# One row of a spectral-attention block, rescheduled: inverse transform behind the first v product, other buffer order, final products behind the last tile, v factor on GpSimd

**Profiler page.** The page is one execution under the profiler, slowest core; times in us unless marked ns, Lnnn a source line. Parts: engine busy times, 40 slices in busy tenths (PEclk is TensorE's granted clock), DMA queues, the critical chain, the costliest instruction groups (busy, mean ns, idle before and its releaser), DMA issues.

```text
span 12137.1 us, 447980 instructions
## 1 busy us (share of the span) xinstructions
PE 9809.0 (81%) x177420; PEld 6941.3 (57%) x177420; DVE 9689.1 (80%) x16014; ACT 6755.8 (56%) x11762; POOL 5508.5 (45%) x4371
## 2 busy tenths in 40 slices
PE   1108999988888888788888887888888878888887
PEld 1105555546666666566666665666666656666665
DVE  7877777768888888688888886888888868888887
ACT  1103333336666666566666665666666656666665
POOL 0000000015565655456565654565565546565655
PEclk9999999989999999899999998999999989999999
DMA  7872333234555555455555554555555445555554
GB/s 298 316 281 72 88 87 87 87 72 84 96 91 95 90 95 92 75 91 93 94 92 95 91 96 70 96 89 96 91 93 94 86 81 91 96 91 96 90 97 83
DMA packets 1561921, 1274.94 MB, mean 105 GB/s; under 512 B 47709, under 2 KB 1474136, under 8 KB 1545304
## 3 DMA queue, kind: packets, MB, share of 16 engines
q1 hardware_dynamic: 1561604, 1271.87, 49.6%
q10 hardware_dynamic: 200, 1.29, 0.0%
HBM read 937.44 MB, written 335.54 MB: 105 GB/s over the span
## 4 chain that ended last, share of the span: by engine, by line
PE 37%; DVE 21%; issue 11%; ACT 6%; POOL 1%; DMA 1%; DVEq 1%; SPq 1%; ACTq 0%; POOLq 0%
PE banks L1155 20%; DVE hidden_lo L1372 6%; PE banks L1190 6%; PE banks L1215 5%; PE banks L1147 5%; ACT hidden_hi L1277 4%; DVE ot L1367 4%; DVE prod L1379 3%; DVE var L1350 2%; DVE u_sum L1341 2%; DVE d L1345 2%; ACT kspec L1283 1%; DVE y L1357 1%; PE banks L1204 1%; DVEq L913 1%
## 5 line engine op out<-in xcount | busy, mean ns | idle before, releaser
L1155 PE MATMUL banks<-hidden_lo,G_hi 101*128 101x64 f16 x36864 | 3542.2, 195 | 583.7 <-DVE hidden_lo L1372 352.6
L1155 PEld LDWEIGHTS banks<-hidden_lo,G_hi 101*128 101x128 f16 x36864 | 3349.8, 103 | 1060.4 <-DVE hidden_lo L1372 559.7
L1155 PE MATMUL banks<-hidden_hi,G_lo 101*128 101x64 f16 x36864 | 3527.8, 194 | 14.4 <-issue 14.4
L1155 PE MATMUL banks<-hidden_hi,G_hi 101*128 101x64 f16 x36864 | 3526.5, 194 | 0.0
L1155 PEld LDWEIGHTS banks<-hidden_hi,G_hi 101*128 101x128 f16 x36864 | 3356.8, 103 | 163.4 <-issue 163.4
L1155 PEld LDWEIGHTS banks<-hidden_hi,G_lo 101*128 101x128 f16 x36864 | 3356.4, 103 | 2.9 <-issue 2.9
L1372 DVE SCALAR_TENSOR_TENSOR hidden_lo<-banks,hidden_hi 100x576 f16<-100x576 f32 x4096 | 3020.0, 753 | 393.6 <-ACT hidden_hi L1277 382.8
L1277 ACT ACTIVATE hidden_hi<-banks 100x576 f16<-100x576 f32 x4096 | 2577.4, 649 | 775.4 <-PE banks L1147 770.5
L1009 POOL TENSOR_SCALAR band<-raw,in_a_cur 113x258 f32<-113x258 f32 x2560 | 2347.0, 940 | 241.6 <-DMA raw<-in_x_dram 123.4
L1147 PE MATMUL banks<-hid_cur_hi,wins_lo 49*128 49x144 f16 x16384 | 1729.0, 229 | 627.5 <-DVE d L1345 278.8
L1033 POOL TENSOR_SCALAR xa<-xa,a_cur,c_cur 128x2048 f32<-128x2048 f32 x256 | 525.2, 2052 | 3541.7 <-DMA xa<-in_x_dram 3541.7
(11 more groups left out here) (202 smaller groups left out, 16891.9 us busy)
## 6 DMA issues: line engine op xcount, KB each, us to landing
xs<-in_x_dram SPq DMA_DIRECT2D x128, 2048.0 KB, 7.4
xa<-in_x_dram SPq DMA_DIRECT2D x512, 512.0 KB, 9.1
out_dram<-ot SPq DMA_DIRECT2D x512, 512.0 KB, 6.0
raw<-in_x_dram SPq DMA_DIRECT2D x496, 481.9 KB, 7.1
mixed<-local_scratch SPq DMA_DIRECT2D x512, 128.0 KB, 8.4
xl<-in_x_dram SPq DMA_DIRECT2D x192, 224.0 KB, 2.8
local_scratch<-y SPq DMA_DIRECT2D x192, 192.0 KB, 2.1
xl<-in_x_dram SPq DMA_DIRECT2D x128, 256.0 KB, 3.0
```

Of the source, the lines that this page charges most:

```text
L1155: last = nc.tensor.matmul(to, G[g][:, ch, columns], hidden[h][:, o, :], start=n == 0, stop=n == 2)
```

**Timings so far.**

| what | value |
|---|---|
| time, median of 3 runs | 12155.73 us (12137.32 to 12163.81) |
| profiled execution: its time, its span | 12139.01 us, 12137.1 us |
| granted TensorE clock, mean of the span | 0.982 |
| PE / DVE / ACT / POOL busy, share of the span | 81% / 80% / 56% / 45% |
| chain that ended last, by engine | PE 37%, DVE 21%, issue 11%, ACT 6%, POOL 1%, DMA 1% |
| s tiles, low halves: DVE L1372 x4096 | 3020.0 us, mean 753 ns |
| s tiles, high halves: ACT L1277 x4096 | 2577.4 us, mean 649 ns |
| final products: PE L1215 x2048 | 1162.8 us, mean 652 ns |
| copies of v: ACT L1290 x1536 | 906.7 us, mean 590 ns |

**Task.**

```python
def fsas(x, hid_w, hid_b, dw_w, dw_b, ln_w, ln_b, out_w, out_b):   # PS = 8
    hidden = conv1x1(x, hid_w, hid_b)                              # 48 -> 144 channels
    dw = conv_general_dilated(hidden, dw_w, 3x3, depthwise) + dw_b
    q, k, v = jnp.split(dw, 3, axis=1)
    out = irfft2(rfft2(patch(q)) * rfft2(patch(k)), s=(PS, PS))    # per 8x8 patch
    out = channel_layernorm(out, ln_w, ln_b)                       # over 48 channels
    return conv1x1(v * out, out_w, out_b)
# x + last_conv1x1(concat(local branch of 16 channels, fsas(...)))
```

**Change tried.** On TensorE the three inverse transforms all stand behind v0, ahead of v1 and v2. The tiles take the pairs of banks in the order 2, 4, 0, and the waits of tiles 1 and 2 change places with it. The final product f1 moves from behind s11 to behind s12, f2 from behind s13 to behind s15, where f3 stands; the sums on VectorE move to behind s13 and s15. The product with v moves from VectorE to GpSimd, and two of VectorE's four window steps move from v0 to q3 and q4. GpSimd scales the next band ahead of the residual instead of behind it.

```diff
@@ -917,12 +917,12 @@
             eng.wait_ge(fin_dve, count + FIN0)
 
         BLOCKS = [f"s{m}" for m in range(NS1)] + [f"q{q}" for q in range(NQK)] + [f"v{r}" for r in range(NV)]
-        PLAN = {"s2": ["t0"], "s4": ["t1"], "s6": ["t2"], "s8": ["t3"], "s10": ["f0"], "s11": ["f1"], "s13": ["f2"],
-                "s15": ["f3"], "v0": ["o0"], "v1": ["o1"], "v2": ["o2"]}
+        PLAN = {"s2": ["t0"], "s4": ["t1"], "s6": ["t2"], "s8": ["t3"], "s10": ["f0"], "s12": ["f1"],
+                "s15": ["f2", "f3"], "v0": ["o0", "o1", "o2"]}
         PLAN_ACT = {"s0": ["c0"], "s2": ["x0"], "s3": ["c1"], "s4": ["x1"], "s5": ["r0"], "s6": ["x2"], "s7": ["r1"],
                     "s8": ["x3"], "q0": ["w0"], "q2": ["w1"], "q3": ["w2"], "q4": ["w3"]}
-        PLAN_DVE = {"s3": ["e0"], "s5": ["e1"], "s11": ["f0"], "s12": ["f1"], "s14": ["f2"],
-                    "q0": ["f3"], "q1": ["y0"], "q2": ["y1"], "v0": ["w0", "w1", "w2", "w3"], "v1": ["a0"],
+        PLAN_DVE = {"s3": ["e0"], "s5": ["e1"], "s11": ["f0"], "s13": ["f1"],
+                    "s15": ["f2", "f3"], "q3": ["w0"], "q4": ["w1"], "v0": ["w2", "w3"], "v1": ["a0"],
                     "v2": ["b0", "a1", "b1"]}
 
         def rows_of_batch(eng, b, row):
...
@@ -973,7 +973,7 @@
 
         def s1_slot(m):
 
-            return (2, 0, 4)[m % 3]
+            return (2, 4, 0)[m % 3]
 
         def rows_of_image(tensor, b, j, h):
 
...
@@ -997,7 +997,7 @@
                 nc.gpsimd.memset(raw[0:NF + 1, :, 0:1], 0.0).then_inc(m_set, 1)
                 nc.gpsimd.memset(raw[LO:LO + NF + 1, :, HWID + 1:HWID + 2], 0.0).then_inc(m_set, 1)
                 pool.wait_ge(m_set, NSET)
-                for s in (xa_done, band_z, n_pool, w_pool, b_pool):
+                for s in (xa_done, band_z, n_pool, w_pool, b_pool, y_pool):
                     pool.sem_inc(s, 1)
 
                 def scale_band(k):
...
@@ -1026,6 +1026,16 @@
                         after(pool, w_pool, NCH * k + c + 1)
                         pool.sem_inc(pool_passed, 1)
                         nc.gpsimd.tensor_tensor(chunk, chunk, across(ln_b), ALU.add).then_inc(b_pool, 1)
+                        after(pool, b_pool, NCH * k + c + 1)
+                        pool.sem_inc(pool_passed, 1)
+                        after(pool, t_mm, NFIN * k)
+                        pool.sem_inc(pool_passed, 1)
+                        pool.wait_ge(v_act, 3 * (k + 1) + 2)
+                        pool.sem_inc(pool_passed, 1)
+                        nc.gpsimd.tensor_tensor(y[:, c * 8:(c + 1) * 8, :].rearrange("p m n -> p (m n)"),
+                                                d[:, c, :, :].rearrange("p i c -> p (i c)"),
+                                                vpix[:, c * CHP:(c + 1) * CHP, :].rearrange("p i c -> p (i c)"),
+                                                ALU.mult).then_inc(y_pool, 1)
 
                 def scale_residual(k):
                     after(pool, xr_in, 32 * (k + 1))
...
@@ -1041,8 +1051,8 @@
                         scale_band(k0 + j)
                     with pool.Fori(1, NPR - 2) as j:
                         normalize(k0 + j - 1)
+                        scale_band(k0 + j + 2)
                         scale_residual(k0 + j - 1)
-                        scale_band(k0 + j + 2)
                     for j in range(NPR - 2, NPR + 1):
                         normalize(k0 + j - 1)
                         scale_residual(k0 + j - 1)
...
@@ -1132,9 +1142,9 @@
                 def s1(k, m):
 
                     if m == 1:
+                        after(pe, d_dve, NCH * k)
+                    elif m == 2:
                         pe.wait_ge(v_act, 3 * k + 2)
-                    elif m == 2:
-                        after(pe, d_dve, NCH * k)
                     elif m >= 3:
                         after(pe, s1_dve, 16 * k + m - 2)
                     after(pe, wins_lo, NWP * k + m // (NS1 // 2) * 2 + 2)
...
@@ -1198,7 +1208,7 @@
                         after_final_sums(pe, NFIN * k)
                     else:
                         after(pe, x_act, NFIN * k + f)
-                    after(pe, y_dve, NCH * k + f // 2 + 1)
+                    after(pe, y_pool, NCH * k + f // 2 + 1)
                     for i in range(4):
                         to = banks[0:2 * NF, BT, :].rearrange("p (r s m x) -> p s r m x", r=PS, s=2, m=4)[:, :, :, i, :]
                         last = nc.tensor.transpose(to, y[:, 4 * f + i, :], K["identity"][:, :]
...
@@ -1285,7 +1295,7 @@
 
                 def copy_v(k, r):
                     after(act, v_mm, 3 * k + r + 1)
-                    after(act, y_dve, NCH * k)
+                    after(act, y_pool, NCH * k)
                     for s in range(2):
                         last = nc.scalar.activation(by_patch(vpix[PX * s:PX * (s + 1), :, r * VB:(r + 1) * VB]),
                                                     from_bank(banks[0:PX, r % 2 * 2:r % 2 * 2 + 2, :]
...
@@ -1328,7 +1338,7 @@
             @block.vector
             def _(dve):
                 v = nc.vector
-                for s in (wins_lo, s1_dve, qk_dve, u_dve, d_dve, var_dve, y_dve):
+                for s in (wins_lo, s1_dve, qk_dve, u_dve, d_dve, var_dve):
                     dve.sem_inc(s, 1)
                 dve.sem_inc(fin_dve, FIN0)
 
...
@@ -1342,21 +1352,13 @@
 
                 def centre(k, c):
                     after(dve, u_dve, NCH * k + c + 1)
+                    after(dve, y_pool, NCH * k)
                     v.scalar_tensor_tensor(d[:, c, :, :], u_sum[:, c, :].unsqueeze(2).to_broadcast([128, CHP, NF]),
                                            -1.0 / NF, pixels(c), ALU.mult, ALU.add).then_inc(d_dve, 1)
 
                 def variance(k, c):
                     after(dve, sq_act, NCH * k + c + 1)
                     v.tensor_reduce(var[:, c, :], sq[:, c, :, :], AX, ALU.add).then_inc(var_dve, 1)
-
-                def times_v(k, c):
-                    after(dve, b_pool, NCH * k + c + 1)
-                    after(dve, t_mm, NFIN * k)
-                    dve.wait_ge(v_act, 3 * (k + 1) + 2)
-                    halves = y[:, c * 8:(c + 1) * 8, :].rearrange("p m n -> p (m n)")
-                    v.tensor_tensor(halves, d[:, c, :, :].rearrange("p i c -> p (i c)"),
-                                    vpix[:, c * CHP:(c + 1) * CHP, :].rearrange("p i c -> p (i c)"), ALU.mult
-                                    ).then_inc(y_dve, 1)
 
                 def final(k, f):
                     if f == 0:
...
@@ -1383,7 +1385,7 @@
 
                 def row(*which):
                     run_row(PLAN_DVE, {"s": hidden_lo, "q": spectral_product, "v": lambda k, r: None},
-                            {"a": channel_sums, "b": centre, "e": variance, "y": times_v, "f": final,
+                            {"a": channel_sums, "b": centre, "e": variance, "f": final,
                              "w": window_lo}, *which)
 
                 dve.wait_ge(m_set, NSET)
```

More of the change, by code:

```diff
@@ L896, in program @@
         b_pool = sem("norm_biased")
-        y_dve = sem("v_multiplied")
+        y_pool = sem("v_multiplied")
         t_mm = sem("pixels_transposed")
```

**Forecast.** No single engine was taken to bound a row: TensorE in the q and v blocks, ScalarE and VectorE alternately in the tiles. 0.9 - 0.4 = 0.5 us a row over 252 rows, 126 us, gave 12030 us, between 11900 and 12180.

**Effect.** New time over old: 0.9727, so faster.

The changed kernel took 11830.74 us (median of four runs, 11824.71 to 11832.04) against 12158.01 us for the kernel before: a ratio of 0.9727 with a 95% interval of 0.9714 to 0.9739, or 327 us less. The prediction was 12030 us, from 11900 to 12180 us; the direction held, the size did not.

A forecast was written before the change was run, and what follows sets the result against it.

The forecast's parts named there:

- The end of the tiles: End of each row's tiles: moving a final product and sum off the chain was to gain 0.9 us a row of 1.8.
- The v factor: Product with v, moved from VectorE, where it mostly filled idle time, to GpSimd: was to save next to nothing.
- The band first: GpSimd scaling the next band ahead of the residual: was to meet long slack there, with no gain counted.
- The start of the tiles: First tiles of a row: later v copies start the first high half 0.75 us later; 0.35 us slack, 0.4 us a row lost.
- The wait for the centred pixels: TensorE at the start of the tiles: this wait, 278.8 us in 252 rows, was to go through earlier inverse transforms.
- The case that the prediction held against itself: Later v copies delay ScalarE's chain 0.9 us, tiles' end gains 0.5: 0.4 us a row lost, about 12255 us; slower: chance 0.15.

**Why the prediction was off.**

**What made the kernel faster.** There are two causes. The larger is the end of the tiles: with the final products f2 and f3 behind the last tile, TensorE works in the time in which it waited for ScalarE and VectorE to finish that tile (352.6 us in all before, 12.3 us after), and the stretch from ScalarE's high half of the eleventh tile to VectorE's low half of the last one falls from 7.78 us to 6.63 us a row, in every run with these plans and in none without them. The products on TensorE and their sums on VectorE moved together in every run, so their shares are not known. The second is that VectorE's product with v no longer runs into GpSimd's normalizing: the q blocks fall from 10.17 us to 9.57 us a row, and to 9.56 us where nothing but GpSimd's order was changed. The early inverse (all three inverse transforms behind v0, with its buffer order and window steps) costs a part of it again: with it alone the kernel took 12213.5 us against 12158.9 us, and with everything but it 11707.2 us against 11830.7 us for the whole change.

**The end of the tiles, predicted at 0.9 us a row.** The mechanism was right and the size too small: 1.15 us was measured. The prediction gave back half of the 1.8 us that the final product and its sum took on the chain; about a third was in fact given back. In a row that was followed after the change, the two late products take 1.98 us and end at 7566.11, just ahead of the last low half at 7566.19, so they hold up nothing.

**The v factor, predicted to save next to nothing.** This is the step that failed. The prediction said that the product "mostly filled idle time" on VectorE, and that TensorE is the limit while the q blocks run. In the row that its lines come from, each product takes 0.95 us and the q blocks 9.55 us, among the fastest of the run. Over all rows the product took 1292 ns in the mean, up to 2.6 us, because it reads two SBUF tiles and is held while a GpSimd instruction runs; the spectral products behind it, and TensorE's q blocks behind them, waited (220.3 us in all before, 52.6 us after). Where normalizing ended later still, a product waited for it at its semaphore instead (23 times, 24.2 us). That was 0.60 us a row, over some 250 rows 150 us, more than the whole gain of 126 us that was forecast.

**The band first, predicted to meet long slack.** It does not only fit in: with this swap of two lines alone the kernel took 11981.8 us, 177 us less, since normalizing then ends ahead of the product. The collision can be removed, wholly or for the most part, in three ways: the sum of f3 earlier (208 collisions become 69), the product moved, or the band first (3 are left). That is why the gains of the single parts do not add up: 411 us for the final products and their sums, 155 us for the product and 177 us for the band. In the whole change the move to GpSimd is superfluous (11822.2 us without it).

**The start of the tiles, predicted to lose 0.4 us a row.** The direction held, and the size came out near: 0.43 us net, and 124 us in all when the early inverse was undone. The agreement in size is luck, as the reason was half right. Later v copies delay the first high half by 0.67 us, of which the first tiles win back 0.45 us; so 0.22 us is lost to the v copies. The other 0.21 us comes from stretches at a lower TensorE clock, which the prediction had not seen. The wait for the centred pixels, 278.8 us, did go as it said, and brought no net gain: what follows it is limited by ScalarE. The case that the prediction held against itself, a loss of 0.4 us a row with 0.9 us lost at the start and only 0.5 us gained at the end, did not come: the end gained 1.15 us.

**The sum.** Measured: 1.15 + 0.60 - 0.43 = 1.32 us a row, against 0.9 + 0 - 0.4 = 0.5 us. Of the difference of 0.82 us, 0.60 us is the v factor and 0.25 us the size of the first term; the start of the tiles takes 0.03 us off.

**What to carry to other kernels.**

Read an instruction's mean and its longest time beside the one row that you follow: a mean of 1292 ns against 949 ns free says that something holds it, even if the row at hand shows nothing. Where VectorE reads two SBUF tiles, ask what GpSimd does at that moment; reordering GpSimd's work, or what it waits for, can be as good as moving the instruction. A wait that is large in total (278.8 us) is worth only what the next limit leaves of it: here ScalarE stood right behind it.

**What was not expected of the hardware.**

Inside the images (the fourth to the 62nd row of each), the granted TensorE clock fell 64 times in the kernel after and 5 times in the kernel before; it fell 76 times with the early inverse alone and 57 times with all of the change but the product on GpSimd. In the four other runs it fell 0 to 11 times, and never in the one with all of the change but the early inverse. So the many falls come with the early inverse. Stretches of one row of the kernel after (busy us of each engine, then the granted clock, the DMA share and GB/s):

```profile
7548.00:7550.00 2.00, 1.57 (x48) 1.34 (x44) 0.41 (x1) 1.64 (x4) 2.00 (x4) 1.00 0.00 1
7550.00:7552.90 2.90, 1.83 (x37) 1.16 (x31) 2.08 (x3) 2.90 (x6) 2.90 (x4) 1.00 0.00 0
7552.90:7556.30 3.40, 3.40 (x34) 2.57 (x32) 3.17 (x6) 3.37 (x8) 2.99 (x3) 0.50 0.31 72
7556.30:7558.00 1.70, 1.70 (x36) 1.28 (x36) 1.70 (x3) 1.59 (x5) 1.52 (x2) 0.99 1.14 161
```

At the start of the tiles TensorE was busy for 1.83 of 2.90 us, with two waits for low halves of 1.1 us together; then the clock stood at 0.50, its level of 1.2 GHz, for 3.4 us, and came back. In that row the stretch from the fourth to the eleventh high half took 7.13 us instead of 6.84 us, and in the next, where the lower level lasted 6.8 us, about 8.0 us. Of 240 rows, 173 had the full clock in that stretch and took 6.84 us in the mean, against 6.83 us in the kernel before; the other 67 took 7.54 us. So the lower clock accounts for nearly all of the 0.21 us a row, some 50 us in all, by which the mean of that stretch rose, and it rose in the runs with the early inverse only. What in the order of TensorE's work brings the fall was not isolated. In a row of the kernel before TensorE was busy for only 0.99 of 2.10 us at that place (7566.90 to 7569.00), and the clock stayed at 1.00. The inverse, the buffer order and the window steps went together in every run that had them.
